# A six-stage decoder kernel: norm roots on ScalarE, clustering constants built a stage ahead, hashes and expert routing moved forward in their stages

## The chip, the cores and the metric

The kernel runs on one core of a Trainium2 chip. The metric is the device time of one execution, in microseconds (us), as the median of several runs. Times inside a run come from one profiled execution of the kernel. The engines are named as in the profile: PE (TensorE), PEld (its weight loads), DVE (VectorE), ACT (ScalarE), POOL (GpSimd), SP (SyncE, which starts transfers).

## The reference, cut to what matters

Two pre-norm layers, three sub-blocks each, on x of shape (2, 512, 128). Each sub-block adds to the residual, and each reads its own normalised copy of x, so there are six norms.

```python
def _layernorm(x, axis=-1, eps=1e-05):
    m = jnp.mean(x, axis=axis, keepdims=True)
    v = jnp.var(x, axis=axis, keepdims=True)
    return (x - m) / jnp.sqrt(v + eps)

x = x + _L0_attn_ref(_layernorm(x), ...)           # stage MESA
x = x + _L0_xattn_ref(ctx_1024, _layernorm(x))     # stage WARP
x = x + _L0_ffn_ref(_layernorm(x), ...)            # stage TERN: weights and activations rounded
x = x + _L1_attn_ref(_layernorm(x), ...)           # stage CLUS
x = x + _L1_xattn_ref(ctx_1024, _layernorm(x), ...)# stage PERC
x = x + _L1_ffn_ref(_layernorm(x), ...)            # stage MOE

# CLUS: per head 16 hash bits of each query, then 10 rounds of k-means (L1, 25 clusters) over them
hsh = (jnp.einsum('bhsd,de->bhse', q, R) > 0).astype(x.dtype)
labels = kmeans_l1(hsh, 25, 10)
# MOE: a shared expert and one of 8 experts for each token
idx = jnp.argmax(xf @ Wg, axis=-1)
out = geglu(xf, w1s, w2s, w3s) + where(idx == e, geglu(xf, W1[e], W2[e], W3[e]), 0)  # summed over e
```

## The kernel before, in words

The 1024 tokens lie as 8 groups (G) of 128 partitions by 128 columns in `m.x`. The six stages run one after the other; each engine has a program of its own for each stage, written out by hand, and semaphores order the engines. ACT, DVE and POOL meet at the end of every stage (`stage_end`, `stage_wait`). A stage's scratch tiles lie in one arena in SBUF, so an address can belong to different tiles in different stages; in the profile they all have the name `arena`. A stage may name an `early` POOL program, which POOL runs at the end of the stage before.

**Norms.** Each stage begins with `layer_norm` on DVE: `bn_stats` and `bn_aggr` for the 8 groups, variance plus eps into `rstd`, a wait, and 8 `tensor_scalar` (L110) which normalise. What it waits for is `rstd_gpsimd`: one POOL `tensor_tensor` of 128x8 with the operation pow and the exponent -0.5 (L119). PE then turns the 8 groups (`turn_tokens`, L128), and ACT copies the result to `xT` (`read_turned`).

**TERN** rounds activations: DVE has 8 `tensor_scalar` of 128x128 and one of 128x1024 for x, and for each of the 8 groups two `tensor_scalar` of 128x512 (L1037 is the first of the two) beside smaller ones. POOL does the norm's root there and nothing else. The weights were rounded in the same way in MESA (L923).

**CLUS, start.** POOL (`clus_gpsimd`) first clears 40 semaphores, does the norm's root, and after the norm builds the constants of the stage: memsets, 24 affine selects, iotas. PE (`clus_tensor`) projects q and k with tokens as columns (L1201), then q and v with tokens as rows (L1209), and then takes the hashes of the queries (4 matmuls, L1217). It waits for DVE to have made the rotation table `rot` before the hashes; DVE makes it, but signals it behind a wait for POOL's constants (L1524 is DVE's first instruction behind that wait). DVE compares the hashes with zero; PE turns the hash bits to token rows (16 transposes, L1223), and multiplies them with a table of codes (16 matmuls, L1241, three banks in turn); DVE compares each of the 16 results (L1551), and `means_table` comes on DVE ahead of the last two compares. ACT copies the turned hashes (L1502) and spreads the centroid table (`means_spread_table`, L1393), and PE's first k-means distances (L1304) follow. The k-means loop runs on from there.

**PERC** is attention to a short context, with 64 softmax rounds; ACT has the exponentials (L2250) and the last read of the stage (`outT`, L2273).

**MOE.** PE turns the norm, multiplies with the gate (`logits`, L2424), and runs 8 units (4 parts of the shared weights by 2 halves of the tokens): `up` (L2437), ACT's Gelu, DVE's product (`hidden`), `down` (L2446). DVE finds each token's expert from the logits, PE counts (`ranks`, L2454 to L2458), and DVE makes from the counts a slot for each token (`slots`, last instruction L2592). POOL scatters the 8 groups of rows to these slots in DRAM (L2377), SP loads the sorted rows back, 15 tiles of 128 rows in which every tile has one expert. PE reads the 15 expert numbers to registers (L2471), turns the sorted tiles (L2479), and runs 15 tiles through the expert's weights (L2489, L2501, L2512). Meanwhile x plus the shared part goes to DRAM as `base`, and POOL gathers it in sorted order (15 indirect DMAs, L2384). DVE adds it to each tile's result (`answer`, L2620), and POOL sends each tile to its tokens' rows (15 indirect DMAs, L2389).

Of the kernel before, what the change touches and what calls it, by code (L numbers as in the profile page):

```python
# [12 lines left out]
P = 128  # L13
# [79 lines left out]
def layer_norm(dve, own, m, out, twice=False):  # L93
# [21 lines left out]
def rstd_gpsimd(pool, own, m):  # L115
# [854 lines left out]
def tern_scalar(act, own, m):  # L970
    A, bank, s = m.A, m.bank, m.sem
    x_qT, h_qT = (A[n].bitcast(BF16) for n in ("x_qT", "h_qT"))
    own(act.activation(A["silu"][:, 0:1], m.eps[:, 0:1], ACT.Silu))  # L973
# [11 lines left out]
    turned(act, s, G - 1, h_qT, bank)  # L985
    act.wait_ge(s("tern_hT_ready"), G)
# [128 lines left out]
def clus_gpsimd(pool, own, m):  # L1115
    A = m.A
    renew_gpsimd(pool, m)
    rstd_gpsimd(pool, own, m)
# [22 lines left out]
    marks = A["marks"].bitcast(BF16).rearrange("p (n c) -> p n c", c=MARKS)  # L1141
    own(pool.memset(marks[:, :, 0:1], 1.0))
    pool.sem_inc(m.sem("clus_pool_done"), 1)
    own(pool.memset(A["pick_two"], 0.0))
    for k in range(4):
        for bit in range(2):
            for late in range(2):
# [3 lines left out]
                                       pattern=[[-16, 4], [-1, 2], [0, 8 >> k], [0, 1 << k]], channel_multiplier=1))  # L1151
    pool.sem_inc(m.sem("clus_pool_done"), 1)
# [36 lines left out]
CODE_BANKS = (0, 2, 3)  # L1189


def clus_tensor(pe, m):
# [40 lines left out]
    for pair in range(PAIRS):  # L1233
        for half in range(2):
# [9 lines left out]
    pe.wait_ge(s("clus_hash_tokens"), 2)  # L1244
    means_distances(pe, m, Pass(None, 0), 0)
# [243 lines left out]
def clus_scalar(act, own, m):  # L1489
    A, bank, s = m.A, m.bank, m.sem  # L1490
    read_turned(act, m, (0, 1))
    n = 0
    for name in ("qT", "kT", "q_tok", "v"):
        for half in range(2):
            act.wait_ge(s("clus_projected"), n + 1)
            act.activation(A[name][:, half * N:(half + 1) * N], bank[3 + (n if n < 4 else n % 5)], ACT.Copy
                           ).then_inc(s("clus_projected_read"), 1)
            n += 1
    means_both(act, m, Pass(None, 0))
    act.wait_ge(s("clus_hash_turned"), 1)  # L1500
# [3 lines left out]
    act.wait_ge(s("clus_hash_tokens"), 2)  # L1504
    means_later(act, m, Pass(None, 0))
# [10 lines left out]
def clus_vector(dve, own, m):  # L1516
# [28 lines left out]
    own(dve.tensor_copy(A["bits"], bank[7][:, 0:5]))  # L1545
# [284 lines left out]
def clus_scalar2(act, own, m):  # L1830
# [384 lines left out]
def perc_scalar(act, own, m):  # L2215
    A, bank, s = m.A, m.bank, m.sem
    uses = [0]
# [40 lines left out]
    for n in range(B * XH):  # L2258
# [3 lines left out]
        for k in range(CHUNKS):  # L2262
# [56 lines left out]
def perc_gpsimd(pool, own, m):  # L2319
    rstd_gpsimd(pool, own, m)  # L2320
# [526 lines left out]
```

## Time and profile before

| | |
|---|---|
| median of 3 runs | 1244.05 us (1243.29 to 1244.98) |
| profiled execution, its own time | 1242.86 us |
| its span in the trace | 1240.5 us |
| busy PE, DVE, ACT, POOL | 842.2, 863.3, 425.2, 146.2 us |
| MESA, WARP, TERN | to 175, to 328.7, to 374.06 us |
| CLUS, PERC, MOE | to 906, to 1137.7, to 1240.5 us |

The span is what the trace covers from the first to the last instruction; the profiled execution has 2.36 us around it. No engine is busy all the time: the engines wait for one another in turns, so the waits at each place decide, not the totals.

### The profile page before, as it was taken

What the parts mean: (1) busy time and instruction counts of PE and PEld (TensorE: products, weight loads), DVE (VectorE), ACT (ScalarE), POOL (GpSimd) and SP (SyncE); (2) the same over time, 40 slices, a digit from 0 to 9 for tenths busy, and PEclk for the clock granted to TensorE, in tenths of its full rate; (3) what the DMA queues carried; (4) which work ended last, traced back from release to release, by engine and by line L of the source; (5) the groups of instructions that cost most, each with busy time, mean ns of one, the idle gap of its engine ahead of it and who ended that gap; (6) DMA issues with size and microseconds to landing.
All of it is one profiled execution on the core that took longest, in us unless ns stands there. A gap on an engine that the chain in (4) does not pass through costs nothing.

```text
span 1240.5 us, 16420 instructions
## 1 busy us (share of the span) xinstructions
PE 842.2 (68%) x5686; PEld 530.3 (43%) x5699; DVE 863.3 (70%) x2125; ACT 425.2 (34%) x910; POOL 146.2 (12%) x185
## 2 busy tenths in 40 slices
PE   6700845003255768878788756899879999996887
PEld 3300324001223557777777634222234555553555
DVE  4999955875673899999999899888454454543322
ACT  4300003000031324443444343377635455543122
POOL 6000321000006550000000010000010000000363
PEclk9955887555556779999999865799989999998889
DMA  4000002010000040000000142000082000000120
GB/s 135 1 0 0 0 1 27 6 27 16 0 0 1 1 100 3 0 0 0 0 0 0 17 75 57 11 7 11 4 246 15 1 1 1 1 1 1 30 60 13
DMA packets 37391, 26.94 MB, mean 22 GB/s; under 512 B 13352, under 2 KB 33256, under 8 KB 37164
## 3 DMA queue, kind: packets, MB, share of 16 engines
q1 hardware_dynamic: 36124, 24.73, 9.0%
q0 software_dynamic: 1216, 1.59, 0.5%
q8 instruction: 26, 0.43, 0.1%
q14 instruction: 25, 0.20, 0.1%
HBM read 17.55 MB, written 5.73 MB: 19 GB/s over the span
## 4 chain that ended last, share of the span: by engine, by line
PE 40%; DVE 39%; issue 8%; ACT 8%; POOL 3%; DMA 2%; POOLq 0%; DVEq 0%; ACTq 0%; SPq 0%; another core or an unknown queue 0%
PE banks L2160 5%; PE banks L1304 4%; DVE arena L1438 4%; DVE arena L1428 3%; PE banks L2192 2%; DVE arena L472 2%; PE banks L1793 2%; DVE arena L776 2%; PE banks L2489 2%; PE banks L1284 2%; PE banks L1720 2%; PE banks L2202 2%; ACT arena L2223 2%; PE banks L1776 1%; DVE arena L775 1%
## 5 line engine op out<-in xcount | busy, mean ns | idle before, releaser
L1304 PE MATMUL banks<-arena 128*128 128x100 f32 x1408 | 182.0, 288 | 20.9 <-ACT arena L1393 20.9
L1304 PEld LDWEIGHTS banks<-arena 128*128 128x128 f32 x1408 | 171.3, 201 | 25.5 <-issue 10.6
L2289 DVE TENSOR_REDUCE arena<-banks 128x1 f32<-128x589 f32 x64 | 49.3, 771 | 101.7 <-PE banks L2161 101.7
L1438 DVE TENSOR_TENSOR_SCAN arena<-arena 128x400 f32<-128x400 f32 x88 | 89.4, 1016 | 3.0
L1969 DVE TENSOR_REDUCE arena<-banks 128x2 f32<-128x1024 f32 x64 | 75.3, 1219 | 15.2 <-PE banks L1720 15.2
L119 POOL TENSOR_TENSOR rstd<-rstd,minus_half 128x8 f32<-128x8 f32 x6 | 9.9, 1654 | 622.7 <-DVE rstd L106 430.7
L1908 ACT ACTIVATE arena<-banks 128x512 f32<-128x512 f32 x128 | 67.1, 604 | 22.9 <-PE banks L1776 16.8
L1353 ACT ACTIVATE arena<-banks 128x400 f32<-128x400 f32 x88 | 44.4, 504 | 83.9 <-PE banks L1304 83.5
L2160 PE MATMUL banks<-arena 128*128 128x512 f32 x128 | 67.2, 607 | 5.9 <-ACT arena L2223 5.9
L2250 ACT ACTIVATE arena<-banks,arena 128x589 f32<-128x589 f32 x64 | 48.2, 753 | 63.5 <-DVE arena L2290 61.4
L2223 ACT ACTIVATE arena<-banks 128x512 f32<-128x512 f32 (+1 forms) x102 | 59.8, 589 | 26.5 <-PE banks L2137 14.7
L2192 PE MATMUL banks<-arena 128*128 128x512 f32 x128 | 67.5, 609 | 0.3 <-ACT arena L2223 0.3
L1447 DVE TENSOR_TENSOR arena<-arena 128x400 bf16<-128x400 f32 x88 | 54.6, 620 | 2.3
L2202 PEld LDWEIGHTS banks<-ident,arena 128*128 128x128 f32 (+1 forms) x320 | 39.6, 144 | 33.8 <-issue 33.0
L1428 DVE TENSOR_TENSOR arena<-banks,arena 128x400 f32<-128x400 f32 x88 | 49.8, 566 | 5.7 <-PE banks L1304 5.7
L701 PE MATMUL banks<-arena 77*77 77x512 f32 x4 | 3.7, 1069 | 71.1 <-DVE arena L796 71.1
L2202 PE MATMUL banks<-ident,arena 128*128 128x128 f32 (+1 forms) x320 | 47.8, 273 | 0.0
L321 PE MATMUL banks<-ident,arena 128*128 128x128 f32 x8 | 2.0, 428 | 66.3 <-DVEq L519 66.3
L1284 PE MATMUL banks<-arena 128*128 128x100 f32 x176 | 26.7, 298 | 26.7 <-ACT arena L1374 26.5
L973 ACT ACTIVATE arena<-eps 128x1 f32<-128x1 f32 x1 | 0.2, 202 | 120.0 <-DVEq L142 120.0
L1393 ACT ACTIVATE arena<-arena 32x200 f32<-32x200 f32 x88 | 32.8, 373 | 17.6 <-DVE arena L1418 16.8
L2161 PEld LDWEIGHTS banks<-w_xWkv,arena 128*128 128x128 f32 x128 | 24.3, 190 | 30.6 <-issue 30.6
(491 smaller groups left out, 1774.0 us busy)
## 6 DMA issues: line engine op xcount, KB each, us to landing
w_m<-in_L_ffn_W_dram SPq DMA_DIRECT2D x2, 2048.0 KB, 11.5
arena<-in_L_ffn_W_dram SPq DMA_DIRECT2D x8, 256.0 KB, 5.7
clus_parts<-arena SPq DMA_DIRECT2D x1, 1536.0 KB, 5.8
w_m<-clus_parts SPq DMA_DIRECT2D x12, 128.0 KB
arena<-clus_parts SPq DMA_DIRECT2D x12, 128.0 KB
w_xWkv<-in_L_xattn_Wkv_dram SPq DMA_DIRECT2D x1, 1024.0 KB
arena<-w_m SPq DMA_DIRECT2D x2, 512.0 KB
arena<-moe_sorted SPq DMA_DIRECT2D x1, 967.5 KB, 5.5
```

What stands on the lines that cost most here:

```text
L1284: ins = pe.matmul(m.bank[1][:, n * PAIRS // 2 * CL:(n + 1) * PAIRS // 2 * CL], pick[:, n, :], both, start=True, stop=True)
L1304: ins = pe.matmul(out[:, four * 4 * CL:(four + 1) * 4 * CL], code[:, 2 * four + late, t], spread[:, p.b, 2 * four + late, :], start=True, ...
L1428: dve.tensor_tensor(dist[:, g % 2], m.bank[2 + 2 * p.place(g)][:, 0:H * CL], late[:, p.place(g)], ALU.add).then_inc(s("means_added"), 1)
L1438: dve.tensor_tensor_scan(floor[:, g % 2], A["restart"], dist[:, g % 2], 0.0, ALU.add, ALU.min).then_inc(s("means_floor"), 1)
L1447: dve.tensor_tensor(marks[:, p.b * GB + g, :, 1:], floor, floor[:, :, CL - 1:CL].to_broadcast([P, H, CL]), ALU.is_gt).then_inc(s("means_ma ...
L1908: act.activation(pT[:, (GB * quad + k) % 3, j, :], turned_bank(m, at), ACT.Exp, scale=SM_SCALE).then_inc(s("clus_p"), 1)
L1969: dve.tensor_reduce(mx[:, quad % 2, 2 * half:2 * half + 2, j], m.banks[:, at:at + 2, :], AX.X, ALU.max).then_inc(s("clus_s_max"), 1)
L2160: pe.matmul(bank[2 * (u % 2)], q, A["latT"][:, b * N:(b + 1) * N], start=True, stop=True)
L2192: ins = pe.matmul(bank[6 + b], v[:, b * GB + k, h, :], A["pT"][:, k * N:(k + 1) * N], start=(h == 0 and k == 0), stop=False)
L2202: ins = pe.transpose(to[:, g * P:(g + 1) * P], A["p"][:, c:c + rows], m.ident[:, :])
L2223: act.activation(out, bank[4 + r % 2][0:rows, 0:cols], ACT.Identity if bias else ACT.Copy, **bias).then_inc(s("perc_ring_read"), 1)
L2289: own(dve.tensor_reduce(A["max"][:, u:u + 1], flat[u % 2], AX.X, ALU.max))
```

## The change

- **Norms.** The root is taken by ACT (`root_scalar`: Sqrt of 128x8) and DVE's `reciprocal` of 128x8 in place of POOL's pow. `root_table` is a Sqrt of one column, which loads ACT's table ahead: at the start of MESA and at the ends of TERN, CLUS and PERC.
- **CLUS constants.** POOL builds them in `clus_ahead_gpsimd`, an `early` program, within TERN; in CLUS it keeps the clearing, one memset and its later work.
- **CLUS order.** The hash matmuls stand directly behind the projections of q and k, and `rot` is signalled ahead of the wait for constants. The token-row projections come in four pieces (`tokens(4)` to `tokens(7)`), the last three of them between the code matmuls; the 16 hash transposes come after the twelfth code matmul. DVE's `means_table` comes ahead of the last four compares.
- **MOE.** The logits come behind the first `up`, `ranks` ahead of all `down`; `slots` ahead of DVE's third product. The expert numbers are loaded in five threes between `up` and `down` of the later units. POOL adds `base` to each tile, ahead of its DMA, in place of DVE, which now only copies.

```diff
@@ layer_norm, root_scalar, root_table
     dve.wait_ge(m.sem("rstd_ready"), m.norms)
+    own(dve.reciprocal(m.rstd[:, :], m.rstd[:, :]))
...
-    pool.wait_ge(m.sem("variance_ready"), m.rstds)
-    pool.tensor_tensor(m.rstd[:, :], m.rstd[:, :], m.minus_half[:, :], ALU.pow).then_inc(m.sem("rstd_ready"), 1)
     pool.wait_ge(m.sem("normed"), m.rstds)
...
+def root_scalar(act, m):
+    m.roots += 1
+    act.wait_ge(m.sem("variance_ready"), m.roots)
+    act.activation(m.rstd[:, :], m.rstd[:, :], ACT.Sqrt).then_inc(m.sem("rstd_ready"), 1)
+def root_table(act, own, m):
+    own(act.activation(m.root[:, 0:1], m.eps[:, 0:1], ACT.Sqrt))
@@ clus_gpsimd: what stood here up to the wait for clus_code_read is clus_ahead_gpsimd now, but for:
+    renew_gpsimd(pool, m)
+    pool.sem_inc(m.sem("clus_pool_done"), 1)
+    norm_left_alone(pool, own, m)
...
+    own(pool.memset(marks[:, :, 0:1], 1.0))
     pool.sem_inc(m.sem("clus_pool_done"), 1)
@@ clus_tensor
-    pe.wait_ge(s("clus_projected_read"), 8)
+    pe.wait_ge(s("clus_projected_read"), 2)
     pe.wait_ge(s("clus_vector_done"), ROT_READY)
...
+    tokens(4)
     pe.wait_ge(s("clus_hash_ready"), 4)
...
+            if n in (2, 6, 8):
+                tokens({2: 5, 6: 6, 8: 7}[n])
+            if n == 4:
+                means_pick(pe, m, Pass(None, 0))
+            if n == 11:
+                hashes_turned()
@@ clus_vector
+    dve.sem_inc(s("clus_vector_done"), 1)
     dve.wait_ge(s("clus_pool_done"), CONSTANTS)
-    dve.sem_inc(s("clus_vector_done"), 1)
...
-        if n == 2 * PAIRS - 2:
+        if n == 2 * PAIRS - 4:
             means_table(dve, own, m, Pass(None, 0))
@@ perc_scalar
+    root_scalar(act, m)
...
+        if not more:
+            root_table(act, own, m)
         if n % XH == XH - 1:
             act.wait_ge(s("perc_weighed"), CHUNKS * (n + 1))
             act.activation(A["outT"], bank[6 + n // XH], ACT.Identity, bias=m.fold_bias[:, XH:XH + 1]).then_inc(s("perc_out_read"), 1)
@@ moe_gpsimd
     for t in range(TILES):
+        c = slice(t * P, (t + 1) * P)
+        if t % GB == 0:
+            pool.wait_ge(s(f"moe_base_loaded{t // GB}"), 16 * min(GB, TILES - t))
         pool.wait_ge(s("moe_y"), t + 1)
+        own(pool.tensor_tensor(A["y"][:, c], A["y"][:, c], A["base"][:, c], ALU.add))
         pool.indirect_dma_start(out=m.out, out_offset=bass.IndirectOffsetOnAxis(ap=ids[:, t, D:ROW], axis=0),
@@ moe_tensor
+    def load_experts(count):
+        pe.wait_ge(s("moe_experts"), 1)
+        for t in range(len(which), min(len(which) + count, TILES)):
+            which.append(pe.value_load(expert[0:1, t:t + 1], min_val=1, max_val=XP))
+    pe.wait_ge(s("xT_ready"), turned - 1)
     up(0)
+    logits()
+    up(1)
+    ranks()
     for n in range(UNITS):
-        if n + 1 < UNITS:
+        if n and n + 1 < UNITS:
             up(n + 1)
-        if n == 2:
-            ranks()
+        if n >= 3:
+            load_experts(3)
         down(n)
@@ moe_vector, answer
-        dve.tensor_tensor(A["y"][:, c], bank[6 + t % 2][:, 0:D], A["base"][:, c], ALU.add).then_inc(s("moe_y"), 1)
+        dve.tensor_copy(A["y"][:, c], bank[6 + t % 2][:, 0:D]).then_inc(s("moe_y"), 1)
```

On PE at the start of CLUS, before: L1201 are the projections, L1209 the token-row projections, L1217 the hashes, L1223 the hash transposes, L1229 the code bits, L1241 the codes, L1284 the first centroids and L1304 the first distances.

```order
L1201 MATMUL banks<-xT,w_cWk 128x512 x2
L1209 MATMUL banks<-w_cWq,xT 128x128 x8
L1209 MATMUL banks<-w_cWv,xT 128x128 x8
L1217 MATMUL banks<-arena 128x512 x4
L1223 MATMUL banks<-identb,arena 128x128 x16
L1229 MATMUL banks<-ones,arena 128x1 x5
L1241 MATMUL banks<-arena 128x512 x5
L1284 MATMUL banks<-arena 128x100 x4
L1241 MATMUL banks<-arena 128x512 x11
L1304 MATMUL banks<-arena 128x100 x28
```

The same place of the changed kernel: L1226 projections, L1233 hashes, L1242 token rows, L1260 bits, L1269 codes, L1319 centroids, L1251 transposes, L1339 distances.

```order
L1226 MATMUL banks<-xT,w_cWk 128x512 x2
L1233 MATMUL banks<-arena 128x512 x4
L1242 MATMUL banks<-w_cWq,xT 128x128 x4
L1260 MATMUL banks<-ones,arena 128x1 x5
L1269 MATMUL banks<-arena 128x512 x3
L1242 MATMUL banks<-w_cWq,xT 128x128 x4
L1269 MATMUL banks<-arena 128x512 x2
L1319 MATMUL banks<-arena 128x100 x4
L1251 MATMUL banks<-identb,arena 128x128 x16
L1269 MATMUL banks<-arena 128x512 x4
L1339 MATMUL banks<-arena 128x100 x28
```

The hashes moved ahead of the 16 token-row matmuls, which now stand in fours among the codes, and the transposes moved from ahead of the codes to behind the twelfth of them.

On PE at the start of MOE, before: L2418 turns the norm, L2424 are the logits, L2437 the `up` matmuls, L2446 the `down`, L2454 to L2458 the counts.

```order
L2418 MATMUL banks<-ident,arena 128x128 x8
L2424 MATMUL banks<-w_mWg,xT 128x8 x8
L2437 MATMUL banks<-xT,w_m 128x512 x4
L2446 MATMUL banks<-arena 128x128 x4
L2437 MATMUL banks<-xT,w_m 128x512 x2
L2446 MATMUL banks<-arena 128x128 x4
L2437 MATMUL banks<-xT,w_m 128x512 x2
L2454 MATMUL banks<-arena 128x64
L2456 MATMUL banks<-arena,ones_b 128x64 x7
L2458 MATMUL banks<-arena,ones_b 128x8 x8
```

The same place of the changed kernel: L2467 turns, L2478 logits, L2492 `up`, L2509 to L2513 counts, L2501 `down`, and L2523 the loads of expert numbers.

```order
L2467 MATMUL banks<-ident,arena 128x128 x8
L2492 MATMUL banks<-xT,w_m 128x512 x2
L2478 MATMUL banks<-w_mWg,xT 128x8 x8
L2509 MATMUL banks<-arena 128x64
L2511 MATMUL banks<-arena,ones_b 128x64 x7
L2513 MATMUL banks<-arena,ones_b 128x8 x8
L2501 MATMUL banks<-arena 128x128 x4
L2492 MATMUL banks<-xT,w_m 128x512 x2
L2523 TENSOR_LOAD arena
L2523 ISA x2
```

The counts moved ahead of two `down` and two `up`, and the loads of the expert numbers, which stood behind the last `down`, now stand in threes between the last units.

On POOL at the end of MOE, before: L2377 is the scatter, L2384 the gathers of `base`, L2389 the results' DMAs.

```order
L2377 DMA moe_sorted<-arena 1920x129 x8
L2380 MEMSET arena 128x1920
L2384 DMA arena<-moe_base,arena 128x128 x15
L2389 DMA out_dram<-arena 1024x128 x15
```

The same place of the changed kernel: L2419 clears `base`, L2423 scatters, L2429 gathers, and then L2437 adds and L2438 sends, 15 times in turn.

```order
L2419 MEMSET arena 128x1920
L2423 DMA moe_sorted<-arena 1920x129 x8
L2429 DMA arena<-moe_base,arena 128x128 x15
L2437 TENSOR_TENSOR arena<-arena 128x128
L2438 DMA out_dram<-arena 1024x128
```

An addition stands ahead of each of the 15 DMAs now, and the memset moved ahead of the scatter.

## Rows read from the trace of the kernel before

**Rows 1.** The page, part 4: the chain that ended last, by engine.

```profile
PE 40%; DVE 39%; issue 8%; ACT 8%; POOL 3%; DMA 2%; POOLq 0%; DVEq 0%; ACTq 0%; SPq 0%; another core or an unknown queue 0%
```

**Rows 2.** Line L110: idle time of DVE before it, us, times.

```profile
  POOL rstd L119: 11.1, 6
```

**Rows 3.** Timelines: start, us, engine, work, count [idle before, released by].

```profile
336.79 0.20 DVE L1005 RECIPROCAL arena<-arena 128x8 f32<-128x8 f32 x1
...
912.59 1.09 PE L128 MATMUL banks<-ident,xn 128*128 128x128 f32 x8 [0.54 <-DVE xn L110]
```

**Rows 4.** Timeline of the start of CLUS.

```profile
387.29 2.55 PE L1201 MATMUL banks<-xT,w_cWk 128*128 128x512 f32 x4
...
397.41 0.16 DVE L1524 TENSOR_REDUCE arena<-arena 128x1 f32<-128x4 f32 x1 [16.20 <-POOLq L1143]
397.45 6.07 PE L1217 MATMUL banks<-arena 128*128 128x512 f32 x8 [4.04 <-DVEq L1523]
404.31 1.07 PE L1223 MATMUL banks<-identb,arena 128*128 128x128 bf16 x16 [0.79 <-DVE arena L1536]
407.01 3.38 DVE L1551 TENSOR_SCALAR arena<-banks,arena 128x512 f32<-128x512 f32 x5 [0.23 <-remote]
407.68 1.94 ACT L1502 ACTIVATE arena<-banks 128x1024 bf16<-128x1024 bf16 x2
...
417.95 1.53 ACT L1393 ACTIVATE arena<-arena 32x200 f32<-32x200 f32 x4 [6.35 <-DVE arena L1418]
419.62 4.77 PE L1304 MATMUL banks<-arena 128*128 128x100 f32 x21 [1.97 <-ACT arena L1393]
```

**Rows 5.** Timelines of MESA and TERN: DVE beside POOL, and alone.

```profile
21.34 1.33 DVE L923 TENSOR_SCALAR arena<-w_tg,w_inv 128x512 f32<-128x512 f32 x1
22.59 0.64 DVE L923 TENSOR_SCALAR arena<-w_tu,w_inv 128x512 f32<-128x512 f32 x1
...
345.95 0.49 DVE L1037 TENSOR_SCALAR arena<-arena 128x512 f32<-128x512 f32 x1
```

**Rows 6.** Windows: us, busy PE, PEld, DVE, ACT, POOL, PEclk, DMA, GB/s.

```profile
335.33:374.06 38.73, 17.14 (x86) 8.01 (x88) 29.76 (x81) 11.30 (x17) 0.00 (x0) 0.50 0.00 0
380.93:408.62 27.69, 21.07 (x86) 12.55 (x87) 9.52 (x39) 7.89 (x16) 23.30 (x38) 0.74 0.00 1
```

**Rows 7.** ACT in PERC (timelines), and a table load (groups of ACT).

```profile
921.36 0.75 ACT L2250 ACTIVATE arena<-banks,arena 128x589 f32<-128x589 f32 x1
...
1134.72 0.69 ACT L2273 ACTIVATE arena<-banks,fold_bias 128x512 f32<-128x512 f32 x1 [1.22 <-PE banks L2194]
...
L2533 ACT ACT_TABLE_LOAD x1 | 1.3, 1283 | 0.0
```

**Rows 8.** MOE ahead of the slots: a window, and the slots in the timeline.

```profile
1155.47:1160.69 5.22, 5.22 (x31) 3.22 (x30) 1.38 (x2) 1.20 (x2) 0.00 (x0) 1.00 0.00 0
...
1162.94 0.17 DVE L2592 CAST arena<-arena 128x8 int32<-128x8 f32 x1
```

**Rows 9.** MOE: a step of the chain, and the loads of expert numbers (line L2471).

```profile
1181.20 2.96 issue
...
L2471 PEldq TENSOR_LOAD <-arena x15: 295/304/716, 1173.3 to 1183.4; - x15
```

**Rows 10.** POOL at the end: timelines, its group of gathers, a step of the chain.

```profile
1183.43 1.05 POOL L2384 DMA_INDIRECT arena<-moe_base,arena  x1 [7.56 <-DMA moe_base<-x]
...
L2384 POOL DMA_INDIRECT arena<-moe_base,arena x15 | 15.0, 1003 | 11.8 <-DMA moe_base<-x 7.6 <-issue 4.0 <-DVE arena L2620 0.3
...
1234.07 0.73 issue
...
1236.08 0.98 POOL L2389 DMA_INDIRECT out_dram<-arena  x1 [0.30 <-issue]
```

**Rows 11.** POOL's additions and products elsewhere: lines L1160 and L202, ns min/median/max.

```profile
L1160 POOL TENSOR_TENSOR arena<-arena x4: 2125/2405/2729, 420.4 to 433.0; 128x1024 f32<-128x1024 f32 x4
...
L202 POOL TENSOR_TENSOR arena<-arena x7: 1558/1638/1641, 129.1 to 155.7; 128x384 f32<-128x384 f32 x7
```

More of the change, by code:

```diff
@@ L56, in __init__ @@
         self.renewed = {}
-        self.norms = self.rstds = self.turns = self.reads = self.rows = self.outs = 0
+        self.norms = self.rstds = self.roots = self.turns = self.reads = self.rows = self.outs = 0
     def xT_count(self):
@@ L596, in warp_gpsimd @@
     A = m.A
-    rstd_gpsimd(pool, own, m)
+    norm_left_alone(pool, own, m)
     own(pool.memset(A["big"], BIG))
@@ L985, in tern_scalar @@
     turned(act, s, G - 1, h_qT, bank)
+    root_table(act, own, m)
     act.wait_ge(s("tern_hT_ready"), G)
@@ L1151, in clus_gpsimd @@
                                        pattern=[[-16, 4], [-1, 2], [0, 8 >> k], [0, 1 << k]], channel_multiplier=1))
+assert max(sum(TERN[n]) for n in TERN) <= CLUS["pick_m"][0]
+def clus_gpsimd(pool, own, m):
+    A = m.A
+    renew_gpsimd(pool, m)
+    pool.sem_inc(m.sem("clus_pool_done"), 1)
+    norm_left_alone(pool, own, m)
+    marks = A["marks"].bitcast(BF16).rearrange("p (n c) -> p n c", c=MARKS)
+    own(pool.memset(marks[:, :, 0:1], 1.0))
     pool.sem_inc(m.sem("clus_pool_done"), 1)
@@ L1228, in clus_tensor @@
     for k in range(5):
-        ins = pe.matmul(bank[7][:, k:k + 1], rows[0:1, k, :], m.ones[0:1, 0:1], start=True, stop=True)
+        ins = pe.matmul(bank[1][:, k:k + 1], rows[0:1, k, :], m.ones[0:1, 0:1], start=True, stop=True)
     ins.then_inc(s("clus_bits"), 1)
@@ L1490, in clus_scalar, with read @@
     A, bank, s = m.A, m.bank, m.sem
+    root_scalar(act, m)
     read_turned(act, m, (0, 1))
[L1492 to L1498, printed above, removed]
+    def read(n):
+        h = slice(n % 2 * N, (n % 2 + 1) * N)
+        act.wait_ge(s("clus_projected"), n + 1)
+        act.activation(A[("qT", "kT", "q_tok", "v")[n // 2]][:, h], bank[3 + n if n < 4 else TOKEN_BANKS[n - 4]], ACT.Copy
+                       ).then_inc(s("clus_projected_read"), 1)
+    for n in range(5):
+        read(n)
     means_both(act, m, Pass(None, 0))
+    read(5)
+    means_later(act, m, Pass(None, 0))
+    read(6)
+    read(7)
     act.wait_ge(s("clus_hash_turned"), 1)
@@ L1912, in clus_scalar2 @@
     summed(B * QUADS - 1)
+    root_table(act, own, m)
 def clus_vector2(dve, own, m):
@@ L2270, in perc_scalar @@
                 exps(GB * (n + 1) + k)
+        if not more:
+            root_table(act, own, m)
         if n % XH == XH - 1:
@@ L2319, in perc_gpsimd @@
 def perc_gpsimd(pool, own, m):
-    rstd_gpsimd(pool, own, m)
+    norm_left_alone(pool, own, m)
 PERC_LOADS = 3 + 4 + 2 + 1
@@ L2370, in moe_gpsimd @@
     A, s = m.A, m.sem
-    rstd_gpsimd(pool, own, m)
+    norm_left_alone(pool, own, m)
     rows = A["rows"].rearrange("p (g n) -> p g n", g=G)
+    own(pool.memset(A["base"], 0.0))
     pool.wait_ge(s("moe_cleared"), 32)
@@ L2379, in moe_gpsimd @@
     ids = A["sorted"].bitcast(I32).rearrange("p (t n) -> p t n", t=TILES)
-    own(pool.memset(A["base"], 0.0))
     pool.wait_ge(s("moe_sorted_loaded"), 16)
@@ L2417, in moe_tensor, with logits @@
     for g in range(G):
-        ins = pe.transpose(bank[g // GB][:, (g % GB) * P:(g % GB + 1) * P], rows[:, g, 0:D], m.ident[:, :])
+        ins = pe.transpose(bank[6 + g // GB][:, (g % GB) * P:(g % GB + 1) * P], rows[:, g, 0:D], m.ident[:, :])
         if g % GB == GB - 1:
             ins.then_inc(s("turned"), 1)
-    pe.wait_ge(s("xT_ready"), m.xT_count())
     pe.wait_ge(s("moe_loaded"), 16 * 5)
-    for g in range(G):
-        ins = pe.matmul(bank[4][:, g * XP:(g + 1) * XP], m.xT[:, g * P:(g + 1) * P], w["mWg"][:, :], start=True, stop=True)
-    ins.then_inc(s("moe_logits"), 1)
+    turned = m.xT_count()
+    def logits():
+        pe.wait_ge(s("xT_ready"), turned)
+        for g in range(G):
+            ins = pe.matmul(bank[4][:, g * XP:(g + 1) * XP], m.xT[:, g * P:(g + 1) * P], w["mWg"][:, :], start=True, stop=True)
+        ins.then_inc(s("moe_logits"), 1)
     pe.wait_ge(s("moe_w3_loaded"), 16 * (XP + 1))
@@ L2592, in moe_vector @@
     dve.tensor_copy(A["slot_i"].bitcast(I32), A["slot"]).then_inc(s("moe_slots"), 1)
-    for n in range(3, 5):
-        hidden(n)
+    hidden(2)
     passed = A["passed"][0:1, :].rearrange("p (t e) -> p t e", e=XP)
@@ L2600, in moe_vector @@
     dve.tensor_copy(A["expert_i"].bitcast(I32)[0:1, :], A["expert"][0:1, :]).then_inc(s("moe_experts"), 1)
-    for n in range(5, UNITS):
+    for n in range(3, UNITS):
         hidden(n)
@@ L2679, in declare @@
     m.minus_half = m.sb("minus_half", [P, G])
+    m.root = m.sb("root", [P, 1])
     m.norm_w, m.tiny, m.eps = m.sb("norm_w", [P, 1]), m.sb("tiny", [P, 1]), m.sb("eps", [P, 1])
```

81 lines of the change are left out of this document (37 added, 44 removed).

## The prediction

> **What bounds the kernel now.** I read the chain of waits first. It goes through PE and DVE in about equal shares, and 8% of it is "issue" [rows 1]. So there is no engine to relieve; the worth of each edit is the wait that it shortens, where that wait is the last to end. Then I read the places that the diff touches: DVE's idle time ahead of the norms [rows 2], the start of CLUS [rows 4], what POOL does in TERN and in CLUS [rows 6], and in MOE the way from the logits to the sorted tiles and POOL's end [rows 8 to 10]. The reader should see two waits that are long for what is behind them: DVE stands 16.20 us for POOL's constants, and the hash matmuls stand behind DVE [rows 4]; and PE stands 2.96 us in "issue" while the sorted tiles have landed, because it still reads expert numbers [rows 9].
>
> **Norms.** DVE idles 11.1 us in six waits for POOL's root, 1.85 us each [rows 2]. In place of that come a Sqrt on ACT, a reciprocal on DVE and three hand-offs. The reciprocal of 128x8 takes 0.20 us [rows 3]. The trace before has no Sqrt of 8 columns; ACT's 200 columns take 1.53 / 4 = 0.38 [rows 4] and its 589 columns 0.75 [rows 7], a slope of 0.001 per column, which leaves 0.20 for 8. A hand-off is about 0.04: PE starts that much behind DVE at 397.45 [rows 4]. So the new wait is 0.20 + 0.20 + 3 x 0.04, say 0.55, and each norm gains 1.30. Five of the six norms have PE waiting behind them. In PERC PE has other work and idles only 0.54 ahead of the transposes [rows 3], so no more than that comes out there. 5 x 1.30 + 0.54 = **7.0 us gained**. With a Sqrt of 0.38 and hand-offs of 0.10 it is 5.4; with everything at its shortest 7.5. The table loads that this adds are 1.28 us each [rows 7]; those at the ends of TERN and CLUS lie beside DVE's last sums and the next norm's statistics, while ACT has nothing to do. Without that cover each would cost its 1.28 and a 0.20.
>
> **PERC's tables.** Here the cover is thinner. The softmax needs Exp, and with Sqrt loaded in the norm, the Exp table must be loaded ahead of the first exponential, at 921.36 [rows 7], where PE's next scores soon wait for it: I take the whole 1.3. At the end, ACT idles 1.22 ahead of the `outT` read [rows 7], and a load with its Sqrt of one column takes 1.28 + 0.20: 0.3 are left over. **1.6 lost**, between nothing, if the softmax rounds take the first delay up, and 2.0.
>
> **CLUS.** Before, PE ends the projection of k at 387.29 + 2.55 = 389.84, does its token rows, and starts the hashes at 397.45, when DVE comes out of its wait for POOL; they take 6.07 and end at 403.52 [rows 4]. The first compare is at 407.01, 3.49 later; a compare is 3.38 / 5 = 0.68, the spread table ends at 417.95 + 1.53 = 419.48, and the distances start at 419.62 [rows 4]. After, nothing stands between 389.9 and the hashes. PE has just been busy in one piece, so I take them nearer to full clock than before: the mean clock granted over the stretch is 0.74 [rows 6], full speed would be half of 6.07, and the four pieces of the k projection took 0.64 each [rows 4], which would make 5.1. I take 3.5: hashes end at 393.4, the first compare is at 396.9. Sixteen compares of 0.68 and some 1.5 us of waiting for PE's inserted pieces end at 409.2. The twelfth code is done about 405.1, the 16 transposes take 1.07, ACT's two copies 1.94, the spread table 1.53 [rows 4]: 409.7, distances at 409.9. **9.7 us gained**, between 8.0 (hashes at 5.1) and 10.2 (at 3.0). The clearing of the semaphores and the memset that stay on POOL are needed later than this.
>
> **TERN.** The constants have not gone. POOL needs 27.69 us for this work, 23.30 busy in 38 instructions [rows 6], and TERN gives it 38.73 us in which POOL does nothing now [rows 6], so it ends about 11 us ahead of the stage. But DVE is busy 29.76 of these 38.73 [rows 6], and is what TERN waits for. In MESA the same shape of `tensor_scalar` took 1.33 us beside POOL's memset and 0.64 beside its affine selects, and in TERN 0.49 alone [rows 5]. POOL's work covers the 8 roundings and the cast of x and about five or six of the eight groups with two large ones each, some 20 instructions, at 0.64 - 0.49 = 0.15 each: **3.0 lost**, between 1.0 (a third of them meet) and 5.0 (one in six meets at the price of 1.33).
>
> **MOE.** The window from 1155.47 to 1160.69 holds two `down` and two `up`, 5.22 us of PE without a gap [rows 8], and the counts now go ahead of them; the product that DVE does first takes about 0.6 back. Slots, at 1162.94 before [rows 8], are 4.6 earlier, and so are the scatter and the sorted tiles, 1181.20 less 4.6. The expert numbers took from 1173.3 to 1184.0, 0.71 each [rows 9]; between the units I expect them to pass while queued matmuls still run, so PE can turn the sorted tiles at 1176.6 and not at 1184.15: 7.6 earlier. But POOL ends the kernel. Its gathers wait for the stored base and begin at 1183.43 [rows 10]. The units end about 0.9 earlier, and the store no longer runs beside the load of the sorted tiles, some 1.5: 1181.0 (bounds 1180.0 and 1182.5). 15 gathers take 15.0 + 4.0 + 0.3 = 19.3 [rows 10]: 1200.3. Then each of the 15 tiles costs POOL an addition, the wait for it, and the DMA. The DMA is 0.98, and its issue behind a wait 0.73, where it was 0.30 behind another DMA [rows 10]. An addition of 128 columns isn't in the trace: by the columns of L1160 it is 2.125 / 8 = 0.27, by those of L202 1.64 / 3 = 0.55, and as a fixed price all of L202's 1.64 [rows 11]. I take 0.4, between the two that go by columns, and 0.1 for hand-offs: 2.2 a tile, 33.0 in all, end at 1233.3. Before, the last DMA ended at 1236.08 + 0.98 = 1237.06 [rows 10], 3.44 ahead of the span's end at 1240.5; the same tail gives 1236.8. **3.7 us gained**.
>
> **The sum.** 7.0 + 9.7 + 3.7 - 3.0 - 1.6 = 15.8 against the profiled execution's own 1242.86 gives 1227.1. That execution is 1.2 below the median of the runs shown, 1244.05, so the same sum makes 1228.2 of the median: I predict **1228**. All times below are on the median's side too.
>
> **Rivals.**
> - *A, the additions are cheap.* If a tile costs POOL under 2.04 us (an addition of 0.27 and less hand-off), the gathers no longer matter, PE's loop ends the kernel 7.6 earlier, less 1.5 for the added step behind the last tile: 6.1 in place of 3.7, **1226**. For it: 0.27 is L1160's price by column [rows 11]. Against: 0.73 of issue behind a wait leaves 1.31 for all else, and 0.98 of that is the DMA [rows 10].
> - *B, the loads of expert numbers hold PE.* If the matmuls do not cover them, five threes of 3 x 0.71 = 2.1 lie open, 10.7 in all; the units, the stored base and the gathers come 10.7 later, MOE loses 7.0 in place of gaining 3.7: **1239**. For it: before, PE did nothing beside them. Against: they ended at 1184.0 with nothing queued to run [rows 9].
> - *C, the other side: POOL's addition has a high fixed price.* With 1.64 for 128 columns, a tile costs 1.64 + 0.73 + 0.98 + 0.1 = 3.45, 15 of them 51.7, the end is 1255.5, MOE loses 15.0, and the whole is 2.9 slower: **1247**. It decides from about 3.26 a tile. For it: a column of L202 costs twice what one of L1160 does [rows 11], so some of the price is fixed. Against: a fixed 1.6 would leave 0.5 for the 1024 columns of L1160.
> - *D, POOL and DVE shut one another out in TERN.* If each of 20 DVE instructions waits half of POOL's mean instruction, 27.69 / 38 / 2 = 0.36, TERN loses 7.2 in place of 3.0: **1232**. For it: the row of 1.33 [rows 5]. Against: the two rows of 0.64 and 0.49 are the commoner kind. The Trainium skill ("SBUF — State Buffer", Who interferes with whom) states such a rule: VectorE's second port pair is GpSimd's too, the one that starts first holds it for its whole instruction, and copies and `tensor_scalar` can want it. By the rule the 3.0 would be 7.2; the 0.64 beside POOL says that a whole instruction is not always waited out.
> - *E, the next wait in CLUS.* PE's inserted pieces between the codes hold DVE: three groups of 8 pieces at the 5.22 / 31 = 0.17 of [rows 8] are 4.0, and CLUS gains 5.7 in place of 9.7: **1232**. For it: the distances now need the last of four things that end within 2 us. Against: the codes have three banks, so PE runs ahead of DVE.
>
> **How the numbers follow.** The forecast has 0.47, A 0.22, D 0.12, E 0.08, B 0.07, C 0.04. A measurement of this kernel tells about 0.2%, 2.5 us, from no change. A with cheap table loads and little contention reaches 1221; D with E, or D with dear norms, 1236; B and C, 0.11 together, are outside. The forecast's own range is 1224 to 1232. All cases but C are faster; 0.02 of B, with more contention beside it, comes within 0.2%. So 0.94 faster, 0.02 the same, 0.04 slower.
>
> **What would show it.** In the changed profile: DVE's idle ahead of L110's successor about 0.3, with the reciprocal after it; no wait of DVE for POOL at the start of CLUS, and some 20 us from the end of k's projection to the first distances, where it was 419.62 - 389.84 = 29.8; `tensor_scalar` of 512 columns in TERN at 0.6 and above until POOL stops; a table load directly ahead of PERC's first exponential; no gap of PE at the loads between MOE's units; POOL in the last 33 us at 2.2 a tile, and the chain ending on POOL's additions. Wrong would be: PE or DVE as the end of MOE's chain (A), gaps of 2 us between units (B), 3 us and more a tile (C), DVE busy in TERN for over 5 us more (D).

## The result

The changed kernel takes 1224.72 us (median of 4 runs, 1224.28 to 1226.04) beside 1243.78 us of the kernel before on the same chip: a ratio of 0.9843, 95% interval 0.9828 to 0.9859. The profiled execution took 1224.43 us, its span is 1221.4 us, 19.1 less than before. The prediction was 1228, range 1221 to 1236.

Where the 19.1 us lie is read from DVE's first normalising instruction of each stage, which splits the span into seven pieces:

| stage, norm to norm (MOE: to the end) | before | after | difference |
|---|---|---|---|
| ahead of MESA's norm | 9.26 | 8.08 | -1.2 |
| MESA | 170.59 | 169.80 | -0.8 |
| WARP | 153.31 | 151.46 | -1.9 |
| TERN | 45.58 | 47.72 | +2.1 |
| CLUS | 531.65 | 518.48 | -13.2 |
| PERC | 231.67 | 232.80 | +1.1 |
| MOE | 98.44 | 93.06 | -5.4 |

Each piece but the last holds the next stage's norm, which is 1.2 to 1.4 shorter. WARP varies by itself: 151.2 to 153.6 in profiles of kernels that do the same there. So small effects are read from the stages below, not from the totals.

The norms, in TERN's timeline before and after (start, us, engine, line, work, [idle before, released by]):

```profile
331.16 0.17 DVE L106 TENSOR_SCALAR rstd<-meanvar 128x8 f32<-128x8 f32 x1
333.16 2.14 DVE L110 TENSOR_SCALAR xn<-x,meanvar,rstd 128x128 f32<-128x128 f32 x8 [1.83 <-POOL rstd L119]
```

```profile
328.59 0.17 DVE L106 TENSOR_SCALAR rstd<-meanvar 128x8 f32<-128x8 f32 x1
329.10 0.20 DVE L109 RECIPROCAL rstd<-rstd 128x8 f32<-128x8 f32 x1 [0.34 <-ACT rstd L120]
329.34 2.14 DVE L111 TENSOR_SCALAR xn<-x,meanvar,rstd 128x128 f32<-128x128 f32 x8
```

The wait of 1.85 [rows 2] is 0.34, and with the reciprocal DVE normalises 0.75 behind the start of the variance, where that was 2.0, and 2.03 in the mean of the six: 1.28 each. ACT's group of the six roots:

```profile
L120 ACT ACTIVATE rstd<-rstd 128x8 f32<-128x8 f32 x6 | 1.3, 209 | 157.2 <-DVE rstd L106 145.6 <-DVE rstd L104 11.5
```

TERN, timelines at the rounding of x: two rows of DVE before, then POOL and DVE after:

```profile
336.58 0.17 DVE L1004 TENSOR_SCALAR arena<-arena 128x8 f32<-128x8 f32 x1
337.23 1.66 DVE L1009 TENSOR_SCALAR arena<-xn,arena 128x128 f32<-128x128 f32 x8
```

```profile
331.60 1.81 POOL L1133 MEMSET arena<- 128x2048 f32 x1 [139.71 <-DVE xn L111]
333.47 1.44 POOL L1135 MEMSET arena<- 128x1600 f32 x1
```

```profile
331.51 1.22 DVE L1019 TENSOR_REDUCE arena<-xn 128x8 f32<-128x1024 f32 x1
332.76 0.67 DVE L1020 TENSOR_SCALAR arena<-arena 128x8 f32<-128x8 f32 x1
333.47 0.20 DVE L1021 RECIPROCAL arena<-arena 128x8 f32<-128x8 f32 x1
333.71 1.22 DVE L1022 TENSOR_SCALAR arena<-arena 128x8 f32<-128x8 f32 x1
334.96 2.79 DVE L1025 TENSOR_SCALAR arena<-xn,arena 128x128 f32<-128x128 f32 x8
```

The `tensor_scalar` of 8 columns at 332.76 ends at 333.43, when the first memset ends (331.60 + 1.81 = 333.41); the one at 333.71 ends at 334.93, when the second does (334.91). The `tensor_reduce` beside the first memset and the reciprocal beside the second take what they took before (1.22 and 0.20). From norm to the end of the last sum TERN takes 44.47 where it took 40.90.

CLUS after, timeline of the start:

```profile
385.60 1.88 PE L1226 MATMUL banks<-xT,w_cWk 128*128 128x512 f32 x4
...
387.32 3.60 PE L1233 MATMUL banks<-arena 128*128 128x512 f32 x8
...
393.66 7.99 DVE L1591 TENSOR_SCALAR arena<-banks,arena 128x512 f32<-128x512 f32 x12
...
401.84 2.71 DVE L1591 TENSOR_SCALAR arena<-banks,arena 128x512 f32<-128x512 f32 x4
...
403.02 1.52 ACT L1428 ACTIVATE arena<-arena 32x200 f32<-32x200 f32 x4
...
404.68 8.10 PE L1339 MATMUL banks<-arena 128*128 128x100 f32 x56 [1.65 <-DVE arena L1591]
```

DVE's wait of 16.20 and PE's 4.04 [rows 4] are gone, the hashes run directly behind k's projection at full clock (a window of 387.30 to 391.00 shows 1.00; before, 397.40 to 403.50 shows 0.60), 16 compares run without a gap, and the distances start 27.62 behind the norm where it was 40.88: 13.3 gained. But in the rest of CLUS 1.4 of it goes back, 1.2 in the first k-means round. DVE's timeline there, one row before, and after:

```profile
440.85 3.36 DVE L1463 TENSOR_SCALAR arena<-arena 128x50 f32<-128x50 f32 x1
```

```profile
425.00 5.48 DVE L1498 TENSOR_SCALAR arena<-arena 128x50 f32<-128x50 f32 x1
430.52 0.47 DVE L1499 RECIPROCAL arena<-arena 128x50 f32<-128x50 f32 x1
431.02 1.53 DVE L1501 SCALAR_TENSOR_TENSOR arena<-arena 128x50 f32<-128x50 f32 x1
432.59 1.92 DVE L1502 SCALAR_TENSOR_TENSOR arena<-arena 128x50 f32<-128x50 f32 x1
434.54 1.92 DVE L1503 TENSOR_TENSOR arena<-arena 128x50 f32<-128x50 f32 x1
```

and POOL's beside it, before and after:

```profile
437.25 6.92 POOL L1181 MEMSET w_m<- 32x8192 f32 x1 [0.15 <-POOL arena L1158]
```

```profile
423.52 6.92 POOL L1205 MEMSET w_m<- 32x8192 f32 x1 [0.15 <-POOL arena L1182]
430.60 7.75 POOL L1209 CAST w_m<-blk 32x2048 bf16<-32x2048 f32 x4 [0.17 <-POOL w_m L1205]
```

The first instruction of these has 50 columns, has a median of 0.19 over the stage, and ends with POOL's memset (430.44). It took 3.36 before, since DVE came to it 3.60 behind the memset's start, and now comes 1.48 behind it. No term of the prediction had looked there.

MOE after, timelines and groups: the loads of expert numbers, the sorted tiles, the store of base, the gathers:

```profile
L2523 PEldq TENSOR_LOAD <-arena x15: 295/301/636, 1145.5 to 1156.2; - x15
...
1160.04 0.36 SPq L2458 DMA_DIRECT2D moe_base<-x  x1
1161.05 3.63 PE L2543 MATMUL banks<-ident,arena 128*128 128x128 f32 x15 [2.36 <-DMA arena<-moe_sorted]
1164.09 1.04 POOL L2429 DMA_INDIRECT arena<-moe_base,arena  x1 [9.90 <-DMA moe_base<-x]
```

PE waits for the sorted tiles now and no longer for expert numbers [rows 9]. The end, the chain of waits (start, us, what), one of the tiles:

```profile
1211.18 0.03 issue
1211.21 0.48 POOL arena L2437
1211.69 0.03 issue
1211.71 0.03 POOLq L2438
1211.74 0.73 issue
1212.47 0.99 POOL out_dram L2438
```

A tile costs POOL 2.28 (14 steps of 2.31 in the mean, one of them 2.58), in a row of 15, and POOL ends the kernel.

### The profile page after: what moved, and what is told of

Same layout as the page of the kernel before. It is cut to its first block, busy times and chain, and to the rows that moved or that the text cites. A ratio compares the mean times of both kernels' runs of the same rounds, so it can differ in the third digit from the quotient of the medians.

```text
span 1221.4 us, 16463 instructions
## 1 busy us (share of the span) xinstructions
PE 836.5 (68%) x5699; PEld 526.1 (43%) x5699; DVE 871.6 (71%) x2131; ACT 430.4 (35%) x923; POOL 144.6 (12%) x194
## 4 chain that ended last, share of the span: by engine, by line
PE 40%; DVE 39%; issue 8%; ACT 8%; DMA 2%; POOL 2%; DVEq 0%; ACTq 0%; POOLq 0%; SPq 0%
PE banks L2202 5%; PE banks L1339 5%; DVE arena L1473 4%; DVE arena L1463 3%; PE banks L2234 2%; PE banks L1833 2%; DVE arena L790 2%; PE banks L1319 2%; DVE arena L485 2%; PE banks L1760 2%; PE banks L2553 2%; ACT arena L2266 2%; PE banks L2244 2%; DVE arena L789 1%; PE banks L1816 1%
## 5 line engine op out<-in xcount | busy, mean ns | idle before, releaser
L1339 PE MATMUL banks<-arena 128*128 128x100 f32 x1408 | 180.8, 287 | 19.9 <-ACT arena L1428 18.2
L1339 PEld LDWEIGHTS banks<-arena 128*128 128x128 f32 x1408 | 170.0, 200 | 24.3 <-issue 10.6
L1948 ACT ACTIVATE arena<-banks 128x512 f32<-128x512 f32 x128 | 67.1, 605 | 22.6 <-PE banks L1816 22.2
L1319 PE MATMUL banks<-arena 128*128 128x100 f32 x176 | 25.7, 291 | 28.9 <-ACT arena L1409 28.9
L1319 PEld LDWEIGHTS banks<-arena 128*128 128x128 f32 x176 | 22.2, 197 | 32.1 <-ACT arena L1409 32.1
## 6 DMA issues: line engine op xcount, KB each, us to landing
w_m<-in_L_ffn_W_dram SPq DMA_DIRECT2D x2, 2048.0 KB, 11.2
```

The source lines that it names most:

```text
L1319: ins = pe.matmul(m.bank[1][:, n * PAIRS // 2 * CL:(n + 1) * PAIRS // 2 * CL], pick[:, n, :], both, start=True, stop=True)
L1339: ins = pe.matmul(out[:, four * 4 * CL:(four + 1) * 4 * CL], code[:, 2 * four + late, t], spread[:, p.b, 2 * four + late, :], start=True, ...
L1948: act.activation(pT[:, (GB * quad + k) % 3, j, :], turned_bank(m, at), ACT.Exp, scale=SM_SCALE).then_inc(s("clus_p"), 1)
```

## The experiments

Twelve kernels; times are medians, the ratio is to the kernel before on the same chip and run beside it.

**The three parts alone.** Each is the kernel before with one part of the diff.

> The kernel before with the roots on ScalarE and the table loads alone. My theory: five norms give 1.3 each and PERC's 0.5, PERC's two table loads cost 1.7, so about 5.2 us faster than before (1238.6). Rival, the loads are covered: 6.9 us faster. Rival, POOL's root was not what ended the wait: within 1 us of before.

Measured 1236.61 (before 1243.44), ratio 0.9934 (0.9909 to 0.9958); span 1235.6, 4.9 shorter. The times (6.8 by the medians) can't tell the theory from the covered loads, and the profiled run is the slowest of the four. PERC decides: from norm to norm it takes 232.82 where it took 231.67, so the loads aren't covered there.

> The kernel before with the constants built in TERN and the new order of hashes and codes alone. My theory: CLUS gives 12 and TERN loses 3.5, so about 8.5 us faster (1235.3). Rival, most of CLUS's gain came with the earlier ACT root of its norm or a clock that only the changed kernel has: 5 us faster or less. Rival, TERN's loss is ScalarE's table load and not POOL's work: TERN keeps its length here, 12 us faster.

Measured 1239.66, ratio 0.9964 (0.9948 to 0.9981); span 4.9 shorter, a miss in size. By the time the first rival would stand, but norm to distances gave 12.7 without the ACT root. TERN lost 3.5, without any table load in TERN's ACT program, so the second rival falls. The rest of CLUS took 3.4 longer: 1.0 in the first k-means round, beside the memset, 0.6 in the later ones, and 1.8 behind the last, where the granted clock was 0.79, and 0.81 in the kernel before. MOE took 1.8 longer. Of the 1.8, 1.06 lie ahead of the scatters: over the 8 us in which PE's clock rises the mean granted clock was 0.67, and 0.80 in the kernel before.

> The kernel before with the new order and the POOL additions of MOE alone. My theory: 5.4 us faster (1238.4), POOL's gathers 5.6 earlier than before and 2.28 us a tile after them. Rival, the gain of the changed kernel in MOE needs its earlier norm or its table: under 3 us.

Measured 1236.78, ratio 0.9949 (0.9928 to 0.9970); MOE 92.89 where it was 98.44: the gain is MOE's own. By the medians the three parts give 6.8, 3.8 and 6.7, 17.3 in all, where the whole change gave 19.1.

**Constants back.** The changed kernel with `clus_ahead_gpsimd` inside `clus_gpsimd` again.

```diff
-              Stage(CLUS, ..., clus_sync, early=clus_ahead_gpsimd),
+              Stage(CLUS, ..., clus_sync),
@@ clus_tensor
             if n == 4:
+                pe.wait_ge(s("clus_pool_done"), PICKS_READY)
```

> The changed kernel with POOL building the clustering constants behind CLUS's norm again (and PE waiting for them ahead of the first centroids), the new order of PE, ACT and DVE kept. My theory: TERN gets its 3.6 back, but the first centroids wait for the last of POOL's 27.7 us and the distances come 10 to 12 later: 6 to 9 us slower than the changed kernel (1231 to 1234). Rival, the order is what gives the gain and the constants only move contention: as fast as the changed kernel or up to 3.6 faster (1221 to 1225).

Measured 1230.61, ratio 0.9887 (0.9864 to 0.9910). TERN takes 40.91 from norm to sums, as before, and the distances come 39.31 behind the norm in place of 27.62. The time came 0.4 below the range, the wait was another: the first centroids wait only 0.24 for POOL, and what holds is the old wait of DVE for the first constants, in its timeline:

```profile
392.59 0.16 DVE L1594 TENSOR_REDUCE arena<-arena 128x1 f32<-128x4 f32 x1 [16.04 <-POOLq L1196]
```

So the new order without early constants gives 1.6 in CLUS; early constants give the rest.

**Base added on DVE.**

```diff
-        own(pool.tensor_tensor(A["y"][:, c], A["y"][:, c], A["base"][:, c], ALU.add))
...
-        dve.tensor_copy(A["y"][:, c], bank[6 + t % 2][:, 0:D]).then_inc(s("moe_y"), 1)
+        dve.tensor_tensor(A["y"][:, c], bank[6 + t % 2][:, 0:D], A["base"][:, c], ALU.add).then_inc(s("moe_y"), 1)
```

> The changed kernel with the addition of base back on DVE, in the instruction that reads the bank, and POOL sending each tile as before. My theory: POOL's 2.28 us a tile (addition 0.47, issue behind a wait 0.79, DMA 0.99) bound the end; at 1.3 a tile it catches up with PE, whose last tile is done at 1213.4: about 3 us faster than the changed kernel (1221.8). Rival, the end is PE's anyway and POOL only trails it: within 0.5 us. Rival, DVE's waits for the gathers hold PE's tiles: 1 us or more slower.

Measured 1222.05, ratio 0.9813 (0.9797 to 0.9829); MOE 90.72 in place of 93.06. POOL waits for DVE again at the end, in its timeline:

```profile
1210.74 0.98 POOL L2434 DMA_INDIRECT out_dram<-arena  x1 [2.07 <-DVE arena L2680]
1213.27 0.98 POOL L2434 DMA_INDIRECT out_dram<-arena  x1 [1.55 <-DVE arena L2680]
```

This one edit of the change costs about 2: in eight profiles with all of the new MOE it takes 92.33 to 93.12.

**Loads behind the units.**

```diff
-        if n >= 3:
-            load_experts(3)
         down(n)
+    load_experts(TILES)
```

> The changed kernel with the 15 loads of expert numbers behind the last unit again. My theory: between the units they lie under queued matmuls; behind them they are 10.7 us in which PE does nothing, the sorted tiles are turned 8 later, PE's loop then bounds the end and not POOL: 5 to 6 us slower than the changed kernel (1230.3). Rival, the earlier slots alone give MOE's gain, POOL's gathers hide the loads: within 1 us.

Measured 1231.43, ratio 0.9884 (0.9863 to 0.9904); MOE 98.51, 5.4 longer. PE's timeline:

```profile
1159.80 1.16 PE L2501 MATMUL banks<-arena 128*128 128x128 f32 x8 [0.52 <-DVE arena L2629]
1170.61 3.62 PE L2542 MATMUL banks<-ident,arena 128*128 128x128 f32 x15 [9.65 <-issue]
```

All of MOE's gain is gone without the moved loads. PE's last matmul ends 91.2 behind the norm (92.6 in the kernel before, 84.8 in the changed one), and what the earlier slots leave of that, 1.4, goes to POOL's addition, issue and DMA behind the last tile.

**PERC's tables.** Twice: an Exp of one column directly behind the root (`tables_covered`), and behind the first projection's read (`exp_later`); in both the Sqrt load stands behind the last read.

```diff
     project(0)
+    own(act.activation(m.root[:, 0:1], m.eps[:, 0:1], ACT.Exp))
...
-        if not more:
-            root_table(act, own, m)
...
     ring(A["latT"][:, N:])
+    root_table(act, own, m)
```

> The changed kernel with PERC's Exp table loaded directly behind the norm's root (an Exp of one column) and the Sqrt table loaded behind the stage's last read. My theory: the 1.7 us that PERC loses are these two loads: 1.7 us faster than the changed kernel (1223.0). Rival, PERC's loss is the norm that was not on the path, and the loads are taken up by the softmax rounds: within 0.4 us.

Measured 1224.65, ratio 0.9831 (0.9815 to 0.9846): no gain; PERC 234.31, longer. ACT wasn't idle there: the load stood ahead of reads that PE waits for (timelines of ACT and PE).

```profile
896.57 1.28 ACT L2260 ACT_TABLE_LOAD   x1
897.87 0.20 ACT L2260 ACTIVATE root<-eps 128x1 f32<-128x1 f32 x1
898.10 1.07 ACT L2267 ACTIVATE arena<-banks 77x512 f32<-77x512 f32 x2
898.74 3.69 PE L2179 MATMUL banks<-w_xWkv 128*77 128x512 f32 x4 [1.37 <-ACT arena L2267]
```

> The changed kernel with the Exp table loaded behind the first projection's read, where ScalarE idles 3.38 us in the changed kernel, and the Sqrt table behind the stage's last read. My theory: PERC loses 1.6 us to these two loads, and here both are covered: from norm to norm PERC takes 231.2 where it took 232.8, the whole 1223. Rival, as in the run with the load ahead of the first reads: the wait moves and PERC gains nothing.

Measured 1223.46, ratio 0.9830 (0.9812 to 0.9847); PERC 231.13. The order of the change gave 232.07 to 232.83 in eight profiles, so the two loads cost 0.9 to 1.7.

**When POOL builds the constants.** `ahead_later` begins them when x is rounded; `ahead_split` also moves the iotas and lane tables to the end of WARP's POOL program.

```diff
 def clus_ahead_gpsimd(pool, own, m):
     A = m.A
+    pool.wait_ge(m.sem("tern_vector_done"), SCALES)
```

> The changed kernel with POOL's constants begun in TERN when DVE has rounded x, not directly behind the norm: the two long memsets then fall into DVE's idle 3.6 us. My theory, DVE's tensor_scalar waits for the end of whatever POOL instruction runs, so the length of those that it meets decides: about 2.3 us faster than the changed kernel (1222.4). Rival, POOL slows DVE in proportion to the time that they run together: no difference, within 0.5 us.

Measured 1224.95, ratio 0.9834 (0.9818 to 0.9850): a miss. TERN takes 45.00, 0.5 more. The rounding of x is undisturbed, but the first and longest of the four iotas, of 2.63, which in the changed kernel began in DVE's idle time, now meets the rounding of a group (DVE's and POOL's timelines):

```profile
345.23 2.61 DVE L1053 TENSOR_SCALAR arena<-arena 128x512 f32<-128x512 f32 x1
347.88 1.29 DVE L1056 TENSOR_SCALAR arena<-arena 128x512 bf16<-128x512 f32 x1
```

```profile
344.93 2.63 POOL L1144 IOTA arena<- 128x128 f32 x1
```

By the total alone the proportional rival would stand. The two rows, 0.49 and 0.43 alone, speak against it: the first ends 0.28 behind that iota, the second 0.28 behind the next one, of 1.26. So the next expectation's "iotas of 1.25" is only the mean of four (2.63, 1.26, 0.54 and 0.38).

> The changed kernel with the clustering constants in two parts: iotas and the lane tables at the end of WARP's POOL program, behind the last tensor_scalar of that part, and the two memsets and 24 selects in TERN, begun when x is rounded. My theory, a tensor_scalar waits out the POOL instruction that it meets: without the iotas of 1.25 us in TERN, its length from norm to x falls from 44.47 to about 42.1 (40.90 without POOL), the whole 1222.3. Rival, the time of POOL beside DVE decides, not the instructions' length: 43.5 or more.

Measured 1222.06, ratio 0.9818 (0.9801 to 0.9836); TERN 41.88. POOL's 24 selects of 0.36 to 0.74 still run beside DVE, 12.4 us in all, and TERN loses 1.0. So the time that both work doesn't decide; that the length of the single instructions does fits all rows. The long ones are memsets and iotas and the short ones selects, so no run here parts length from kind.

**The zeros of the packed operands.** The memset and the casts of the first k-means round are made in WARP, the casts by ACT.

```diff
 def packed_gpsimd(pool, own, m, b):
-    own(pool.memset(packed(m, b)[64:96], 0.0))
     pool.sem_inc(m.sem("clus_zeroed"), 1)
-    ...
     pool.sem_inc(m.sem("clus_keys"), 1)
@@ zeros_ahead, at the end of warp_gpsimd
+    own(pool.memset(packed(m, 0)[64:96], 0.0))
@@ keys_ahead, at the end of warp_scalar: four casts
+        own(act.activation(keys[:, :, j], ..., ACT.Copy))
```

> The changed kernel with POOL's memset of 32x8192 moved from the first k-means round to the end of WARP's POOL program and the four casts of the keys to ScalarE in WARP. In the changed kernel DVE's instructions of 50 columns in the first k-means round take 5.48, 1.53, 1.92, 1.92, 1.92 us beside these, and 0.19 to 0.21 in later rounds. Theory, DVE waits there for the whole POOL instruction: about 11 us faster than the changed kernel (1213.5). Rival, another engine would bound that round: under 4 us. Rival, DVE waits for it in WARP then: under 6 us.

Measured 1214.46, ratio 0.9750 (0.9736 to 0.9765). From the distances to the next norm it takes 479.65 in place of 490.86: 11.2. In WARP, which takes 155.24, the same memset held the next `tensor_scalar` (two of 77x128, 0.60 in the changed kernel):

```profile
192.62 7.09 DVE L780 TENSOR_SCALAR arena<-ctx,arena 77x128 f32<-77x128 f32 x2 [0.85 <-POOL arena L641]
```

**All of it.** The DVE addition, the later Exp, the split constants and the zeros, these behind a wait for that `tensor_scalar`.

> The changed kernel with base added by DVE, the Exp load behind the first projection, the split constants, and the zeros and key marks of the packed operands made in WARP (the memset behind the last tensor_scalar of that part, where it had held one for 7 us). If the terms add up: 3.0 + 1.6 + 2.4 + 11.2 below the changed kernel, about 1206.5. If they hide one another: 1210 or more.

Measured 1205.47, ratio 0.9661 (0.9638 to 0.9684): 19.2 below the changed kernel, where the terms make 18.2 (by the profiled spans it is 16.9, by the ratios 22.6). So the terms add up, within what these differ by. DVE's timeline in the first k-means round:

```profile
423.68 0.19 DVE L1514 TENSOR_SCALAR arena<-arena 128x50 f32<-128x50 f32 x1
423.90 0.47 DVE L1515 RECIPROCAL arena<-arena 128x50 f32<-128x50 f32 x1
424.40 0.21 DVE L1517 SCALAR_TENSOR_TENSOR arena<-arena 128x50 f32<-128x50 f32 x1
```

## Why the prediction was right, point by point

- **Norms, 7.0.** Right: 5 x 1.28 and the 0.54 that PERC's PE idled [rows 3] are 6.9.
- **PERC's tables, -1.6.** Right in place (the load stands directly ahead of the first exponential, in ACT's timeline after) and about right in size: 0.9 to 1.7.

```profile
907.33 1.28 ACT L2293 ACT_TABLE_LOAD   x1
908.62 0.75 ACT L2293 ACTIVATE arena<-banks,arena 128x589 f32<-128x589 f32 x1
```

- **CLUS, 9.7.** The mechanism was right, the size low: 13.3 to the distances, 11.9 with what the rest of CLUS takes back. The terms: hashes 3.5, measured 3.6, in which there is luck: 3.5 was chosen between 3.0 and 5.1, while the clock of the hashes alone, 0.60, gives 6.07 x 0.60 = 3.6, and the 0.74 that was read is that of the whole stretch. K's projection ended 0.7 earlier behind the norm, since the clock rose sooner (windows of 1 us: full from 8.9 us behind the norm, and from 10.3 before); the first compare came 2.7 behind the hashes, not 3.5; the 1.5 for PE's inserted pieces was nothing, which is rival E refuted; and the distances followed the last compare at once, not 0.7 later. Missing was the memset that DVE then met earlier, with -1.4 in the rest of CLUS.
- **TERN, -3.0.** Sum near (3.6) by luck, construction wrong. Not 20 instructions of 0.15: 2.95 came from four rows of x's rounding (L1020, L1022, L1025, L1029), the first two of which, of 8 columns, waited for long memsets. The first ten instructions of 512 columns lost 1.06, three of them at 0.6 and above, and shorter idle times gave 0.48 back. Rival D named the mechanism and priced it at 7.2 by the mean instruction of POOL; what counts is which of them are met. The row of 0.64 [rows 5], which was held against D, is itself such a wait: POOL's select beside it, of 0.41, ends at 22.95, and the row at 23.23, 0.28 behind it as with the iotas. By the Trainium skill ("SBUF — State Buffer", Who interferes with whom), the port pair is held for a whole instruction, and a VectorE instruction with two SBUF inputs contends only with GpSimd work that reads SBUF. The rows agree: memsets hold `tensor_scalar` (5.48, 7.09), casts also hold a `tensor_tensor` (1.92 for 0.21), and a `tensor_tensor` of 100 columns beside the memset of 6.92 took its usual 0.26.
- **MOE, 3.7.** Bound right (POOL, 2.28 a tile for 2.2; the addition 0.47 for 0.4), start of the gathers mis-sized: they begin 35.75 behind the norm and not 38.9. The store of base took 4.05 from its issue to the first gather, where 1176.06 to 1183.43 was 7.4 beside the sorted load, so 3.3 and not 1.5 came from there, and the units ended 2.0 and not 0.9 earlier. The slots came 6.2 earlier and not 4.6. The granted clock may have a part in both, which the prediction left out: over the second 8 us behind the norm it was 0.99, and 0.80 before. MOE gained 5.4. Rivals A and C fall by the 2.28, B by the loads, which lie under matmuls.

The sum was 15.8; measured 6.9 + 11.9 + 5.4 - 3.6 - 1.7 = 18.9, with 0.1 in MESA and WARP. CLUS and MOE gave 3.9 more than was forecast, and the other terms were 0.8 worse.

## What to carry to other kernels

Work that moves from a stage where it is waited for to one where its engine is idle still meets the engine that bounds that stage: look at which of that engine's instructions the moved ones hold up, and at the longest single one of the moved. When an earlier start is the gain, follow the moved stage on to the next work that is not moved with it. A thing that bounds nothing may do so after the edit: the addition on POOL is 0.47, but with the issue and the DMA behind it a tile makes 2.28, and 15 in a row end the kernel, and the loads of expert numbers, of which nothing is seen under matmuls, are a wait of 9.65 behind them.

## What the runs showed of the hardware that was not expected

A DVE instruction of 50 columns, 0.19 by itself, took 5.48 beside one memset of 6.92. Not every `tensor_scalar` is held: one of one column took 0.15 beside the iota of 2.63, as alone, while one of 512 columns, 0.49 alone, took 2.61 there. And four iotas of one shape took 2.63, 1.26, 0.54 and 0.38, in the order in which their patterns repeat a value once, twice, four and eight times, so a mean of POOL's instructions hides the one that counts.
